# Token lists of 32 experts made together instead of one per slot, in a stage that merges an expert mixture with a state-space scan

**Profile.** One profiled execution on the slowest core, in us unless ns is written; L12 is line 12 of the kernel. 1 busy time (PEld: TensorE's weight loads), 2 busy tenths in 40 slices (PEclk: granted clock), 3 DMA queues, 4 the chain that ended last, 5 costly groups with the idle time before them and its releaser, 6 DMA issues. The chain is left out here.

```text
span 1221.4 us, 16561 instructions
## 1 busy us (share of the span) xinstructions
PE 915.2 (75%) x4944; PEld 662.2 (54%) x4954; DVE 948.2 (78%) x1620; ACT 605.6 (50%) x1206; POOL 573.4 (47%) x423
## 2 busy tenths in 40 slices
PE   6566757999977999999999665576777724675645
PEld 2122235877776988988988342343444423464413
DVE  6898986888855788888888779989999827365665
ACT  5545526232336787787786362244433212454435
POOL 0676622554535554554553113677777730355022
PEclk8688986999997999999999766878888966787857
DMA  3000033111101000000000310333334430000001
GB/s 90 1 1 0 1 96 149 43 34 43 34 5 52 27 14 26 26 13 26 26 13 2 104 41 5 74 78 85 88 87 90 104 65 9 0 1 1 5 1 35
DMA packets 38467, 48.63 MB, mean 40 GB/s; under 512 B 6464, under 2 KB 31056, under 8 KB 37680
## 3 DMA queue, kind: packets, MB, share of 16 engines
q1 hardware_dynamic: 32272, 39.62, 10.6%
q0 software_dynamic: 6144, 8.39, 4.2%
HBM read 40.40 MB, written 7.60 MB: 39 GB/s over the span
## 5 line engine op out<-in xcount | busy, mean ns | idle before, releaser
L1467 POOL TENSOR_TENSOR mix_dbu<-mix_du,mix_b_sb 128x1024 f32<-128x1024 f32 x31 | 87.2, 2813 | 44.9 <-ACT mix_b_sb L1377 41.8
L2023 POOL TENSOR_TENSOR attn_k<-attn_kg,attn_rk 128x512 fp32r<-128x512 f32 x32 | 41.3, 1290 | 127.9 <-ACT attn_rk L1933 112.0
L562 POOL TENSOR_TENSOR ssm_dbu<-ssm_du,ssm_b_sb 128x1024 f32<-128x1024 f32 x31 | 73.1, 2359 | 60.1 <-ACT ssm_b_sb L505 37.1
L254 PE MATMUL bank<-moe_xt,moe_w1s 128*128 128x512 f32 x288 | 75.4, 413 | 7.7 <-ACT moe_act L839 7.7
L627 DVE TENSOR_TENSOR_SCAN ssm_state<-bank,ssm_dbu 128x1024 f32<-128x1024 f32 x32 | 73.1, 2286 | 10.3 <-ACT bank L495 7.7
L1479 POOL DMA_INDIRECT sum_rows<-mix_y,mix_row x32 | 54.5, 1704 | 52.5 <-ACT mix_y L1393 38.4
L866 ACT CAST moe_hid<-moe_scaled 128x512 fp32r<-128x512 f32 x48 | 28.4, 620 | 97.8 <-DVE moe_scaled L982 97.8
L1224 PE MATMUL bank<-mix_prod,ident 128*128 128x512 f32 x128 | 75.8, 724 | 0.0
L1549 DVE TENSOR_TENSOR_SCAN mix_state<-bank,mix_dbu 128x1024 f32<-128x1024 f32 x32 | 73.1, 2283 | 2.8 <-POOL mix_dbu L1467 2.7
L1953 ACT ACTIVATE attn_probs<-bank,attn_shift,attn_rq 128x256 f32<-128x256 f32 x128 | 71.4, 566 | 4.9 <-DVE attn_shift L2072 3.1
L254 PEld LDWEIGHTS bank<-moe_w2s,moe_hid 128*128 128x128 f32 x576 | 72.2, 192 | 1.9
(11 more groups left out here) (391 smaller groups left out, 2676.0 us busy)
## 6 DMA issues: line engine op xcount, KB each, us to landing
mix_gu<-in_gu SPq DMA_DIRECT2D x32, 256.0 KB, 3.4
moe_w<-in_w SPq DMA_DIRECT2D x24, 256.0 KB, 2.6
attn_wqkv<-in_wqkv SPq DMA_DIRECT2D x16, 256.0 KB, 2.7
mix_down<-in_down SPq DMA_DIRECT2D x32, 128.0 KB, 2.1
moe_wraw<-in_up SPq DMA_DIRECT2D x2, 1024.0 KB, 12.7
moe_wraw<-in_down SPq DMA_DIRECT2D x2, 1024.0 KB, 14.5
attn_wo<-in_wo SPq DMA_DIRECT2D x16, 128.0 KB, 2.5
X<-in_x SPq DMA_DIRECT2D x2, 512.0 KB, 6.0
```

The source lines that it names most:

```text
L254: ins = nc.tensor.matmul(out, x(i), y(j), start=not into and first and n == 0, stop=into or (last and n == len(terms) - 1), skip_group_che ...
L562: nc.gpsimd.tensor_tensor(dbu[:, r, :, :], du[:, :, columns(h)], b_sb[:, r, :].unsqueeze(1).to_broadcast([P, 2, HALF]), ALU.mult).then_inc ...
L1467: nc.gpsimd.tensor_tensor(dbu[:, r, :, :], du[:, :, columns(h)], b_sb[:, r, :].unsqueeze(1).to_broadcast([P, 2, HALF]), ALU.mult).then_inc ...
```

**Timings so far.**

| what | before |
|---|---|
| device time, median of 3 runs | 1223.97 us (1222.12 to 1227.27) |
| the profiled execution: time, span | 1223.36 us, 1221.4 us |
| granted TensorE clock, mean over the span | 0.854 |
| busy over the whole span: TensorE, VectorE, ScalarE, GpSimd | 75%, 78%, 50%, 47% |
| the merged stage: first statistics to first scan | 683.25 us to 727.2 us |
| its scan steps, first to last start | 727.2 us to 963.5 us |
| its load of the summed rows issued; add of its output begins | 998.84 us; 1012.13 us |

**Computes.**

```python
# mixture of layer 1 (x: 1024 tokens; 32 routed and 32 null experts, 8 picks, 128 places an expert)
scores = softmax(x @ w_cls.T)
topk_idx = top_k(scores + bias, 8)
w = picked scores / their sum * 1.5
for each expert e < 32:                       # its first 128 tokens, in token order
    g, u = split(x[tokens of e] @ w_gate_up[e])
    out[tokens of e] += w * ((silu(g) * u) @ w_down[e])
out *= 1 + sum of the weights of the null experts
# scan of layer 2 (16 states, 256 channels, 256 steps, 4 sequences), on the context u and not on x
state = state * exp(delta_t * A) + (delta_t * u_t) * B_t
y_t = state . C_t
y = (y + D * u) * silu(z)                     # z: the normed output of the layer before
```

**Patch.** The token lists of all experts are made at once ahead of the experts' slots: a place below 128 is split into two digits (8 x 16), the one-hot of the high digit is weighted with the token number, and its product with the one-hot of the low digit gives each expert's list as a 16 x 16 table; a second product spreads the table over 128 partitions, and a mask and a sum pick each slot's row. The combining weight is written beside the token's values in the table in memory, and so comes with the gathered row. Routing (logits, picks, places) moves ahead of the first scan step. VectorE multiplies the scan's input in every fourth step, GpSimd in the others. A gather is issued one slot ahead of its expert and before the scatter and the input of its slot. The weights and constants of the stage are loaded during the first stage of the kernel and stay in the core's memory. PSUM banks are dealt out anew.

```diff
+    def load_late(self, sp, sem):
+        d = self.d
+        loads = ((self.inT2, d["m2_inT"]), (self.convw2, d["m2_convw"]), (self.cols2, d["m2_cols"]),
+                 (self.a_log2, d["m2_A_log"].rearrange("(t p) n -> p t n", p=P)),
+                 (self.xpT2, d["m2_xpT"].rearrange("(t p) n -> p t n", p=P)), (self.dtT2, d["m2_dtT"]),
+                 (self.cls, d["cls1"]), (self.bias, d["bias1"].partition_broadcast(P)), (self.upper, d["upper"]),
+                 (self.small, d["iota"][0:16].partition_broadcast(P)), (self.own, d["iota"].rearrange("(p a) -> p a", a=1)),
+                 (self.spread, d["spread"]), (self.within, d["within"]))
+        for to, src in loads:
+            sp.dma_start(to[tuple(slice(None) for _ in to.shape)], src).then_inc(sem, 16)
+        sp.wait_ge(sem, 16 * len(loads))
...
+        hot_high = s.sb("hot_high", [P, NT, E1, 8], BF16)
+        hot_token = s.sb("hot_token", [P, NT, E1, 16], BF16)
+        hot_low = s.sb("hot_low", [P, NT, E1, 16], BF16)
+        listed = s.sb("listed", [16, E1, 16], BF16)
...
-        AFTER = 3
+        AFTER = 5
         LAST = E1 - 1
-        SLOTS = E1 + AFTER + 3
-        DECAY, M, HID, B0, C0, Y = 0, 2, 3, 4, 5, 6
-        WIDE = (6, 0)
+        SLOTS = AFTER + E1 + 1
+        EH = E1 // 2
+        DECAY, TURN, HID, B0, C0, Y = 0, 2, 3, 4, 5, 6
+        WIDE = (2, 0)
+        TURN_XN = (Y, B0)
+        on_vector = lambda n: n % 4 == 0
...
+        def wait_inputs(eng, n):
+            wait(eng, dbu_ready_v, vector_inputs(n))
+            wait(eng, dbu_ready_p, pool_inputs(n))
...
+            for e in range(3):
+                load(e)
+            sp.wait_ge(comb_ready, 1)
+            sp.dma_start(xn_table[:, :, DM:DM + E1], comb[:, :, :]).then_inc(rows_out, 16)
+            for e in range(3, E1):
...
-            def find(e):
-                pe.wait_ge(hot_ready, e + 1)
-                wait(pe, row_ready, e)
-                for t in range(NT):
-                    ins = MM(c.bank[:, M, 0:FIELDS], hot[:, e % 2, t, :], fields[:, t, e, :], start=(t == 0), stop=(t == NT - 1))
-                ins.then_inc(found_in_psum, 1)
-            def turn(e, copied):
+            def make_list(k):
+                for e in range(k * EH, (k + 1) * EH):
+                    for t in range(NT):
+                        ins = MM(c.bank[0:16, TURN, e * 16:(e + 1) * 16], hot_token[:, t, e, :], hot_low[:, t, e, :],
+                                 start=(t == 0), stop=(t == NT - 1))
+                ins.then_inc(list_in_psum, 1)
+            def spread_list(k):
+                pe.wait_ge(list_copied, k + 1)
+                wait(pe, row_ready, k)
+                MM(c.bank[:, HID, k * HALF // 2:(k + 1) * HALF // 2], c.spread[:, :], listed[:, k * EH:(k + 1) * EH, :],
+                   start=True, stop=True).then_inc(list_spread, 1)
+            def turn(e):
...
             for n in range(1, SLOTS):
                 e = n - AFTER
-                if is_expert(e - 3):
-                    lower(e - 3)
-                if is_expert(e - 2):
-                    turn(e - 2, min(n + 2, STEPS))
-                    hide(e - 2)
+                if is_expert(e - 1):
+                    lower(e - 1)
+                if is_expert(e):
+                    turn(e)
+                    hide(e)
...
+                if n == 1:
+                    pe.wait_ge(token_ready, 1)
+                    pe.wait_ge(low_ready, 1)
+                    pe.wait_ge(relu_ready, 2)
+                    make_list(0)
+                if n == 2:
+                    spread_list(0)
+                    make_list(1)
+                if n == 3:
+                    spread_list(1)
...
+            def weigh_tokens():
+                a.wait_ge(high_ready, 1)
+                nc.scalar.activation(hot_token[:, :, :, 0:8], hot_high[:, :, :, :], ACT.Copy, scale=c.own[:, 0:1])
+                for t in range(NT):
+                    ins = nc.scalar.mul(hot_token[:, t, :, 8:16], hot_high[:, t, :, :], float(P * (t + 1)))
+                ins.then_inc(token_ready, 1)
...
-                                     scale=found[:, e, 1:2]).then_inc(y_ready, 1)
-            a.wait_ge(w_cols, 16)
-            chain.done(nc.scalar.activation(a_log[:, :, :], a_log[:, :, :], ACT.Exp))
-            chain.done(nc.scalar.mul(a_neg[:, :, :], a_log[:, :, :], -1.0))
+                                     scale=xg[:, e % 4, DM + e:DM + e + 1]).then_inc(y_ready, 1)
...
-            pool.wait_ge(consts, 6 * 16)
-            for k in range(3):
-                ins = nc.gpsimd.tensor_copy(fields[:, :, :, k], token[:, :, k:k + 1].to_broadcast([P, NT, E1]))
-            ins.then_inc(token_set, 1)
+            for et in range(2):
+                nc.gpsimd.tensor_scalar(diagD[:, et, :], c.ident[:, :], cols[:, 2, et:et + 1], None, ALU.mult).then_inc(diag_ready, 1)
+            pool.wait_ge(error_ready, 1)
+            pool.wait_ge(relu_ready, 2)
+            nc.gpsimd.tensor_tensor(relu[:, :, columns(0)], relu[:, :, columns(0)], t_exp[:, :, columns(0)], ALU.subtract).then_inc(relu_fixed, 1)
...
             def gather(e):
-                pool.wait_ge(row_ready, e + 1)
-                wait(pool, turned, e - 3)
+                pool.wait_ge(row_ready, e // EH + 1)
+                wait(pool, y_ready, e - 3)
...
             for n in range(1, SLOTS):
                 e = n - AFTER
-                if is_expert(e - 3):
-                    scatter(e - 3)
-                if n + 1 < STEPS:
+                if is_expert(e + 1):
+                    if e + 1 == 0:
+                        pool.wait_ge(rows_out, 2 * 16)
+                        pool.wait_ge(xn_out, 16)
+                    gather(e + 1)
+                if is_expert(e - 1):
+                    scatter(e - 1)
+                if n + 1 < STEPS and not on_vector(n + 1):
                     inputs(n + 1)
-                if is_expert(e):
-                    gather(e)
...
+            def inputs(n):
+                h, r = n // STATES, n % 2
+                v.wait_ge(b_copied, n + 1)
+                v.wait_ge(du_ready, h + 1)
+                wait(v, scanned, n - 1)
+                TT(dbu[:, r, :, :], du[:, :, columns(h)], b_sb[:, r, :].unsqueeze(1).to_broadcast([P, 2, HALF]),
+                   ALU.mult).then_inc(dbu_ready_v, 1)
...
-            def make_hot(e):
-                wait(v, found_in_psum, e - 1)
-                TT(hot[:, e % 2, :, :], iota[:, :].unsqueeze(1).to_broadcast([P, NT, P]),
-                   place[:, :, e:e + 1].to_broadcast([P, NT, P]), ALU.is_equal).then_inc(hot_ready, 1)
-            def locate(e):
-                v.wait_ge(found_in_psum, e + 1)
-                def step(k, ins):
-                    ins.then_inc(row_steps, 1)
-                    v.wait_ge(row_steps, 2 * e + k)
-                step(1, nc.vector.tensor_reduce(found[:, e, :], c.bank[:, M, 0:FIELDS].rearrange("p (a b) -> p a b", b=3), AX, ALU.add))
-                step(2, TS(spare[:, e:e + 1], found[:, e, 0:1], 0.0, own[:, 0:1], ALU.is_equal, ALU.mult))
-                STT(row[:, e:e + 1], found[:, e, 0:1], float(N), spare[:, e:e + 1], ALU.add, ALU.add).then_inc(row_ready, 1)
...
+            def split_places():
+                flat = lambda ap: ap.rearrange("p t e -> p (t e)")
+                chain.done(TS(digit[:, :, :], place[:, :, :], -7.5, 1.0 / 16, ALU.add, ALU.mult))
+                chain.done(TS(digit[:, :, :], digit[:, :, :], ROUND, None, ALU.add))
+                chain.done(TS(digit[:, :, :], digit[:, :, :], ROUND, None, ALU.subtract))
+                TT(hot_high[:, :, :, :].rearrange("p t e a -> p (t e) a"), c.small[:, 0:8].unsqueeze(1).to_broadcast([P, NT * E1, 8]),
+                   flat(digit[:, :, :]).unsqueeze(2).to_broadcast([P, NT * E1, 8]), ALU.is_equal).then_inc(high_ready, 1)
+                chain.done(STT(low_digit[:, :, :], digit[:, :, :], -16.0, place[:, :, :], ALU.mult, ALU.add))
+                TT(hot_low[:, :, :, :].rearrange("p t e b -> p (t e) b"), c.small[:, :].unsqueeze(1).to_broadcast([P, NT * E1, 16]),
+                   flat(low_digit[:, :, :]).unsqueeze(2).to_broadcast([P, NT * E1, 16]), ALU.is_equal).then_inc(low_ready, 1)
...
+            def take_rows(k):
+                v.wait_ge(list_spread, k + 1)
+                es = slice(k * EH, (k + 1) * EH)
+                chain.done(TT(masked[:, :, :], c.bank[:, HID, k * HALF // 2:(k + 1) * HALF // 2].rearrange("p (e b) -> p e b", b=16),
+                              c.within[:, :].unsqueeze(1).to_broadcast([P, EH, 16]), ALU.mult))
+                chain.done(nc.vector.tensor_reduce(found[:, es], masked[:, :, :], AX, ALU.add))
+                TS(row[:, es], found[:, es], c.own[:, 0:1], None, ALU.max).then_inc(row_ready, 1)
...
+            other_taps(0, 0)
             ln.vector_tiles(nc, v, c)
+            other_taps(0, 1)
+            copy_turned_xn(0)
             other_taps(1, 0)
-            take_low(0)
+            copy_turned_xn(1)
             other_taps(1, 1)
```

(189 more changed lines are left out.)

119 lines of the change are left out of this document (40 added, 79 removed).

**Effect.** New time over old: 0.9604, so faster.

The changed kernel takes 1175.80 us (median of 4 runs, 1172.05 to 1176.62), against 1223.48 us before. The ratio is 0.9604, with an interval of 0.9579 to 0.9629. The time lies inside the predicted range; 48 us went where 40 were forecast.

What follows compares the result with a forecast made beforehand. VectorE bounds the loop before, GpSimd after, with TensorE close behind. 28 slots take 168 us plus about 4 us preparation, against 210 before; with 2 us saved at the start, about 40 us go: 1183 us, range 1163 to 1205 us.

Steps and rivals of the forecast that it cites:

- The list's price: VectorE's list work per slot: one-hot 1.22 us, row numbers 1.40 us, helpers 0.16 and 0.21 us; about 3.0 us removed.
- GpSimd's work: Per slot, input 2.81, scatter 1.70 and gather 1.65 us: 6.2 us in three slots of four, 5.8 us on average.
- 6.0 us a slot: Estimated slot length from the third step on, GpSimd and TensorE being tied to VectorE by ordered waits; 28 slots take 168 us.
- The preparation of the scan's second half: In the loop, added to the 168 us of the 28 slots: about 4 us.
- the 2 us that were to be saved at the start: Before and around the first slots: routing moves ahead, list making costs about what finding and filling took; 2 us saved.
- The prediction's average: GpSimd's slot at 5.8 us: 6.2 us in three of four, some 4.5 us in the fourth, where a scatter waits for the previous.
- the tail: After the loop, six scatters one behind the other: claimed to stay as it is.
- a stall of TensorE's queue of 20 us: Counter-case: list work in slots 1 to 3 stalls TensorE and GpSimd's issues stretch slots to 7.5 us: about 1240 us.

**Why the prediction was right.**

**The cause.** VectorE bound the loop of the merged stage: it was busy for 203.2 of the 210.3 us of 28 slots. Making all 32 token lists at once took about 3 us of list work out of each slot, as the prediction had it, and VectorE's busy time there fell to 128.8 us, 2.7 us a slot less, though seven inputs of 1.22 us were added to it. The list's work accounts for the gain: with nothing changed but this work, on VectorE and TensorE, confined to one expert, the kernel before took 1174.0 us, as little as the whole change (1175.8 us, against 1223.5 us before). With VectorE's part of it put back, the changed kernel took 1212.85 us: 37 of the 48 us.

**The list's price was right, and two fifths of it were waiting.** The prediction counted 3.0 us a slot, of which 1.40 us was the mean of a row step with 128 results. That step lasts 0.16 us where it meets no product of GpSimd, so 1.24 us of the 3.0 are waiting on average. Of the 32 row steps 12 lasted 0.16 to 0.22 us and 20 lasted 1.62 to 3.39 us, each of the 20 beside a product. Five lines of the timeline of the kernel before (start, duration in us) show the waiting:

```profile
870.80 2.92 POOL L1467 TENSOR_TENSOR mix_dbu<-mix_du,mix_b_sb 128x1024 f32<-128x1024 f32 x1
870.81 2.93 DVE L1573 SCALAR_TENSOR_TENSOR mix_row<-mix_found,mix_spare 128x1 uint32<-128x1 f32 x1
...
873.67 1.21 DVE L1561 TENSOR_TENSOR mix_hot<-mix_iota,mix_place 128x1024 bf16<-128x1024 f32 x1
874.01 1.74 POOL L1473 DMA_INDIRECT mix_xg<-xn_rows,mix_row  x1 [0.30 <-DVE mix_row L1573]
874.80 0.28 DVE L1579 SCALAR_TENSOR_TENSOR mix_both<-mix_tanh,bank 128x128 f32<-128x128 f32 x1
```

The row step and GpSimd's product start within 0.01 us of each other and last 2.93 and 2.92 us: the small step ends when the product does. The gate's step at 874.80, which reads PSUM, takes 0.28 us; one like it took 0.29 us in the middle of a product of the changed kernel, at 841.98 us. The gather's issue beside the one-hot lasts 1.74 us, where the changed kernel shows 0.99. So the list cost both engines time, and its removal shortened GpSimd's part as well.

The Trainium skill, page "SBUF — State Buffer", section "SBUF: two separate sides", says that VectorE and GpSimd share a pair of ports, and that an operation of VectorE with two inputs in SBUF and one of GpSimd that reads SBUF shut each other out for a whole instruction. The trace agrees: 2.93 us for the row step, which reads two SBUF tiles, and no delay of the gate's step, which reads PSUM. One step of the runs does not follow from that sentence: with all inputs on GpSimd, a row step of 128 x 16 elements that reads one SBUF tile and a column of scalars lasted 2.60 us beside a product (0.23 us with the change), while the list's helper of 128 x 1 elements, with the same kind of inputs, kept its 0.21 us. No run here tells what sets the two apart.

**GpSimd took over, at a lower price than predicted.** The prediction put GpSimd's work at 6.2 us in three slots of four, 5.8 us on average, and took 6.0 us a slot. The timeline of GpSimd in the changed kernel, two slots of the steady stretch and the beginning of a third (start, duration in us, idle before with what ended it):

```profile
867.02 0.99 POOL L1514 DMA_INDIRECT mix_xg<-xn_rows,mix_row  x1 [0.16 <-issue]
868.32 1.60 POOL L1520 DMA_INDIRECT sum_rows<-mix_y,mix_row  x1 [0.30 <-ACT mix_y L1429]
869.38 2.93 POOL L1508 TENSOR_TENSOR mix_dbu<-XN,mix_b_sb 128x1024 f32<-128x1024 f32 x1
872.48 0.99 POOL L1514 DMA_INDIRECT mix_xg<-xn_rows,mix_row  x1 [0.16 <-DMA sum_rows<-mix_y,mix_row]
873.77 1.60 POOL L1520 DMA_INDIRECT sum_rows<-mix_y,mix_row  x1 [0.30 <-ACT mix_y L1429]
875.68 0.99 POOL L1514 DMA_INDIRECT mix_xg<-xn_rows,mix_row  x1 [0.30 <-issue]
879.19 1.59 POOL L1520 DMA_INDIRECT sum_rows<-mix_y,mix_row  x1 [2.52 <-ACT mix_y L1429]
```

Gather, scatter and input repeat after 5.46 us (867.02 to 872.48), not 6.2. This term was mis-sized. The gather was priced at 1.65 us from the trace before, where VectorE's one-hot ran beside it, and takes 0.99 us. The rows of scatter and input overlap: the input starts 1.06 us after a scatter of 1.60 us, so that their sum counts about 0.5 us twice. The gaps of 0.16 and 0.30 us ahead of the two issues, which the sum left out, give back some of it.

**The total is nearer than its terms, and that is luck.** From scan 19 to scan 31 a slot takes 5.45 us, not 6.0; over 28 slots that makes the forecast 15 us too long. The preparation of the scan's second half was put at 4 us. VectorE's steps for it add up to 10.3 us in the trace, and the 16 slots from scan 3 to scan 19 took 97.5 us, 10.3 us more than 16 steady ones: here the forecast was 6 us too short. So the loop from scan 3 on took 162.9 us where 172 were forecast. With the 2 us that were to be saved at the start and were not, this makes the 7 us between the forecast of 1183 us and the measured 1175.8 us.

**The sharing does not lower the bound.** The prediction's average counted on the slots without an input on GpSimd to be shorter. In the timeline above no product follows the scatter at 873.77: the next gather goes out at once, at 875.68, but the scatter behind it waits 2.52 us for ScalarE to deliver the expert's result, and not, as the prediction had it, for the scatter before to land. With all inputs on GpSimd a steady slot takes 5.49 us, with a quarter on VectorE 5.45 us, and with half of them on VectorE the whole kernel takes 1176.3 us, no less. Without any sharing the kernel took 1184.85 us, 9 us more. Of this, 6.4 us fall between scan 0 and scan 19, in part through two VectorE steps that fell under a GpSimd product (2.60 instead of 0.23 us and 4.03 instead of 0.68 us).

**Start and tail.** The prediction saved 2 us at the start and nothing in the tail. The way to the first scan grew by 1.4 us, the next three slots shrank by 1.1 us, and the tail of six scatters went from 35.3 to 35.9 us. What it named against itself was a stall of TensorE's queue of 20 us while the lists are made. A delay is there, but small and not made by TensorE: scan 1 to scan 2 takes 14.1 us (732.01 to 746.11) instead of 8.8, and scan 2 to scan 3 takes 7.0 instead of 11.3. In the long one VectorE works 8.1 us on digits and one-hots, and ScalarE weights the one-hots for 4.5 us ahead of the copy that the next input and TensorE wait for. The lists' products take TensorE 3.4 us for each half of the experts.

**What stays open.** Of the 48 us, 37 come back with VectorE's list work. The other 11 were not split further among the list's product on TensorE, the gather that no longer waits for its row and the sharing of the inputs. The kernel with one list makes no others, so it does not show what making all of them would cost without the moves of routing and weights. Of what the kernel without sharing loses, 3.0 us between scan 13 and scan 19 and 2 us outside the scan stay unexplained.

**What to carry to other kernels.**

Take work that repeats per slot out of the engine that binds the loop and do it once for all, even if the single pass costs some 7 us of large operations: the slots pay it back. Before pricing what binds next, ask which of its rows were long only because of the work that goes; a row stretched by a neighbour is no price. A relief of the new bound can be worth nothing where the next wait stands right behind it: look at the slot after the relieved one.

**What the runs showed of the hardware.**

A VectorE step of 128 x 1 elements lasted from 0.16 to 3.39 us, depending on whether it met a GpSimd product of 128 x 1024 elements; a 32 x 512 step that takes 0.68 us lasted 4.03 us under one. In the other direction, a GpSimd indirect issue of 0.99 us lasted 1.74 us beside a VectorE one-hot.
